# A one-row shift of a tile inside SBUF, as one transfer of 127 rows or as two of 112 and 15

## The chip, the cores and the metric

The kernel runs on one core of one Trainium2 chip. The metric is device time in microseconds (us), the median of several executions. One execution was also profiled; its rows are read further below. A core has five engines that run their own instruction streams in order: PE (TensorE, matrix products), DVE (VectorE), ACT (ScalarE), POOL (GpSimd) and SP (SyncE, which here only waits and issues transfers). Transfers run on 16 DMA engines.

## The reference, cut to what matters

Two decoder layers over 16 sequences of 128 tokens and 256 features, each of six stages followed by a layer norm:

```python
x = _layernorm(x + _L0_attn_ref(x, ...))        # latent attention with rotary tables, causal
x = _layernorm(x + _L0_xattn_ref(ctx, x, ...))  # linear attention against the context
x = _layernorm(x + _L0_ffn_ref(x, ...))         # gated, operands quantized to FP4
x = _layernorm(x + _L1_attn_ref(x, ...))        # causal attention with a second, shifted one
x = _layernorm(x + _L1_xattn_ref(x, ctx, ...))  # softmax attention and an MLP
x = _layernorm(x + _L1_ffn_ref(x, ...))         # operands quantized to FP6
```

The change concerns `_L1_attn_ref`. With `v` the heads of `x` and `y_ar` the result of the ordinary causal attention, it needs the next token's row:

```python
e = v[:, :, 1:, :] - y_ar[:, :, :-1, :]
...
y_ma = jnp.einsum('bhqk,bhkd->bhqd', ma, e)
```

So for every sequence, rows 1 to 127 of `x` have to be brought to partitions 0 to 126.

## The kernel before, in words

One sequence is one tile (128 partitions by 256 features); there are 16 tiles, numbered t = 0 to 15. Buffers exist four times (index b = t mod 4), so tile t + 4 reuses what tile t used. Every stage of every tile is a step, and the order of the steps on each engine is written out by hand in the table `ORDER_AT`: for each engine, stage and tile, a place in that engine's stream. Engines meet through semaphores alone. At any time several tiles are in flight at different stages, and each engine goes through its list strictly in order, so a step that waits holds up all steps behind it on its engine.

Around the change:

- Normed rows of a tile stand in `x_[:, b, :]`. The step `norm` on ACT writes them (line 959, an activation with scale and bias). For the first norm of a tile, `l0_norm`, it first waits for `stored[b]` (line 958): the tile that used this buffer before must have been written to memory.
- SP goes through steps of six kinds: `l0_project` loads a transposed tile into `xtin` (line 688), `l1_turn_x` is the shift (line 702), `x1_mask` loads a mask row (711), `x1_scores` loads context and input of a later tile (721, 724), `f1_norm` stores a finished tile (729), and `f0_down` loads two weights once. Each waits for its semaphores first (line 672 holds the wait of `normed`), then issues.
- In SP's list, `l1_turn_x` of tile 4 has place 24, `f1_norm` of tile 2 place 25, and `l0_project` of tile 7 place 26. Tile 6 uses the buffer of tile 2 (b = 2 for both), so its `l0_norm` waits for that store.
- On DVE, `l1_e` (line 1240) reads the shifted rows in `next_` and waits for `came_next[b]` ahead of it (line 1239).
- On PE, the order at this point is: `f0_up2` of tile 5, `x0_turn_x` of tile 6 (line 1547, the transposition of what `l0_norm` wrote), `l1_project` of tile 4 (24 products), `x0_project` of tile 6 (8), `l1_scores` of tile 4 (line 1432 is the helper that records every product), `x1_keys`, `x0_attend`, `f0_turn_h`, `f0_down`.
- `plan_banks` counts, once and in Python, the order in which PE fills each PSUM bank. `mix` builds four PE steps for each layer and tile, `mix0` to `mix3`, whose transpositions fill four shared banks. The first of them claims the banks and the last one announces them full.

Of the kernel before, what the change touches and what calls it, by code (L numbers as in the profile page):

```python
# [14 lines left out]
P = 128  # L15
# [3 lines left out]
GROUP = 4  # L19
ITERS = TILES // GROUP  # L20
HALF = FFN // 2
FK = (FFN + P - 1) // P
TAIL = FK * P - FFN
GU_TILES = 2 * FFN // P

ALU = mybir.AluOpType
# [275 lines left out]

def plan_banks():

    used, where = [0] * 8, {}
    fills = [(name, BANKS[name]) for name in SETUP_FILLS]
    for stage, t in ORDER["PE"]:
        fills += [(name, BANKS[name]) if stage in SETUP_STAGES else ((stage, t, name), int(BANKS[stage + "." + name][t]))
                  for name in STAGE_FILLS.get(stage, [])]
    for key, k in fills:  # L310
        where[key] = (k, used[k])
        used[k] += 1
    return where


WHERE = plan_banks()
OCCUPANT = {place: key for key, place in WHERE.items()}

# [56 lines left out]
def of_turn(i, b, value):  # L375
    return value(i * GROUP + b)


PLACE = {(engine, step): n for engine in ORDER for n, step in enumerate(ORDER[engine])}
# [8 lines left out]
def decoder_kernel(nc, x, xT, ctxT, mask, cols, rows, const, bconst, c_attn, blocks, wqk, cproj,  # L388
                   x0_w, gate_up, down, l1_w, x1_w, w1, w2, fw, out):
    with ExitStack() as ctx:  # L390
        def sb(name, shape, dt=F32):
            return ctx.enter_context(nc.sbuf_tensor(name, shape, dt))

        def sem(name):
            return ctx.enter_context(nc.semaphore(name))
# [52 lines left out]
        x_ = sb("x_", [P, GROUP, D])  # L448
# [7 lines left out]
        next_ = sb("next_", [P, GROUP, D])  # L456
# [52 lines left out]
        def normed(engine, i, name, b):  # L509

            if name in NEW_X:
                engine.wait_ge(x_new, at("ACT", i, NEW_X, name, b))
            else:
                engine.wait_ge(centered, at("DVE", i, CENTERED, name, b))

        def packed(ap):

            return ap.rearrange("p h d -> p (h d)").rearrange("p (a x d) -> p a x d", a=HEADS // 2, x=4)[:, :, 0:4:3, :]

        def paired(ap):  # L520
            return ap.rearrange("p (a e d) -> p a e d", a=HEADS // 2, e=2)
# [47 lines left out]
        came_next = [sem(f"came_next{b}") for b in range(GROUP)]  # L569
# [16 lines left out]
        def place(i, key):  # L586

            return WHERE[key if i is None else (key[0], i * GROUP + key[1], key[2])]

        def wait_full(eng, i, key):  # L590

            k, n = place(i, key)
            eng.wait_ge(full[k], n + 1)
            return bank[k]

        def wait_empty(eng, i, key):

            k, n = place(i, key)
            eng.wait_ge(empty[k], n + 1)

        def wait_empties(eng, i, keys):

            last = {place(i, key)[0]: key for key in sorted(keys, key=lambda key: place(i, key)[1])}
            for key in last.values():
                wait_empty(eng, i, key)

        def emptied(ins, i, key):
            ins.then_inc(empty[place(i, key)[0]], 1)
# [7 lines left out]
        def came_by(i, first, each):  # L616


            return of_turn(i, 0, lambda t: 16 * (t // GROUP * each + first))
# [5 lines left out]
        def _(sp):  # L625
# [44 lines left out]
            def held():  # L670

                sp.sem_inc(tick, 1)
# [25 lines left out]
            def l1_turn_x(i, b):  # L698

                normed(sp, i, "f0_norm", b)  # L700
                held()
                sp.dma_start(next_[0:P - 1, b, :], x_[1:P, b, :]).then_inc(came_next[b], 16)

            def x1_mask(i, b):
                if there(i, b, 2):
# [20 lines left out]
            def f1_norm(i, b):  # L726
                normed(sp, i, "f1_norm", b)
                held()
                sp.dma_start(out[rows_of(i, b, 0), :], x_[:, b, :]).then_inc(stored[b], 16)

            table = {"l0_project": l0_project, "f0_down": f0_down, "l1_turn_x": l1_turn_x, "x1_mask": x1_mask,
                     "x1_scores": x1_scores, "f1_norm": f1_norm}
            for b in range(GROUP):
# [7 lines left out]
        def _(pool):  # L741

            pool.memset(part_ones[:, :], 1.0 / 32).then_inc(part_set, 1)
            pool.memset(v_[:, :, :, :], 0.0).then_inc(cleared, 1)
            pool.memset(w_dn[0:TAIL, FK - 1, :], 0.0).then_inc(cleared, 1)
            pool.memset(rsq[:, 0:1], EPS).then_inc(cleared, 1)
# [90 lines left out]
        def _(act):  # L837
            def copy(i, key, dst, part=None):

                src = wait_full(act, i, key)[:, :] if part is None else part(wait_full(act, i, key))  # L840
                emptied(act.activation(dst, src, ACT.Copy), i, key)  # L841
# [15 lines left out]
            def turn_up(n0):  # L857
                def f(i, b):
                    for n in (n0, n0 + 1):
                        m = min(2, GU_TILES - 2 * n)  # L860
                        copy(None, f"p_gu{n}", w_gu[:, :, 2 * n * P:(2 * n + m) * P],
# [3 lines left out]
            def turn_down(i, b):  # L865
                for n in range(2):
                    copy(None, f"p_dn{n}", w_dn[:, 2 * n:2 * n + 2, :], lambda t: rows2(t[:, :]))
                copy(None, "p_dn2", w_dn[:, 4, :], lambda t: t[:, 0:D])
                copy(None, "p_dn3", w_dn[TAIL:P, 5, :], lambda t: t[TAIL:P, 0:D])

# [165 lines left out]
        def _(dve):  # L1036
# [197 lines left out]
            def l1_e(i, b):  # L1234
                key = ("l1_back", b, "yb")
                src = wait_full(dve, i, key)
                if i + b == 0:
                    dve.wait_ge(cleared, 5)
                dve.wait_ge(came_next[b], came_by(i, 1, 1))
                emptied(dve.tensor_tensor(packed(e_[:, b % 2, :, :]), paired(next_[:, b, :]), paired(src[:, 0:D]),  # L1240
                                          ALU.subtract), i, key)
                wait_empty(dve, i, key)
                dve.sem_inc(e_done, 1)
# [116 lines left out]
            def x1_keys(i, b):  # L1360
# [14 lines left out]
                **{layer + "_scores": softmax(layer, layer + "_scores", 0) for layer in SCALES},  # L1375
                **{layer + "_peaks": softmax(layer, layer + "_peaks", 2) for layer in SCALES},
                "l0_back": back("l0"), "l1_back": back("l1"), "x1_back": back("x1"), "l1_e": l1_e,
                **{layer + "_inv": inverses(layer) for layer in SCALES},
                "l0_out": residual("l0_out", xb_),
# [23 lines left out]
        def _(pe):  # L1403
            def covered(stage, i, b, name):
                return i is not None and COVERED.get((stage, name), 0) >> (i * GROUP + b) & 1 == 1
# [5 lines left out]
            def need_empties(stage, i, keys):  # L1411
                wait_empties(pe, i, [key for key in keys if not covered(stage, i, key[1], key[0] + "." + key[2])])

            def free(i, key, moved=()):

                k, n = place(i, key)
                need_empties(key[0], i, [m for m in moved if place(i, m)[0] != k])
                if n > 0:
                    if i is None or not covered(key[0], i, key[1], "free." + key[2]):
                        pe.wait_ge(empty[k], n)  # L1420
                    before_ = OCCUPANT[k, n - 1]
                    if before_[0] == "l0_lat" and k < 3:
                        last = WHERE["l0_lat", before_[1], "s3"]
                        if i is None or not covered(key[0], i, key[1], "l0_lat.s3"):
                            pe.wait_ge(empty[last[0]], last[1] + 1)
                return bank[k]

            def filled(ins, i, key):
                ins.then_inc(full[place(i, key)[0]], 1)
# [65 lines left out]
            def turn_up(piece, n0):  # L1495

                def f(i, b):
                    pe.wait_ge(rounded_w, R_STEPS * (list(PIECES).index(piece) + 1))
                    for n in (n0, n0 + 1):
                        m = min(2, GU_TILES - 2 * n)  # L1500
                        dst = free(None, f"p_gu{n}")
# [136 lines left out]
            def mix(layer, n):  # L1638

                def f(i, b):  # L1640
                    keys, r = [(layer + "_mix0", b, f"t{g}") for g in range(4)], BANK_ORDER[n]
                    need_empties(f"{layer}_mix{n}", i, [(layer + "_scores", b, S_BANKS[r])])
                    if n == 0:
                        for key in keys:
                            free(i, key)
                    for c in range(4):
                        at0 = 32 * (4 * r + c)
                        for g in range(4):
                            part = slice(32 * g, 32 * g + 32)
                            ins = pe.transpose(bank[place(i, keys[g])[0]][:, at0:at0 + 32],  # L1650
                                               prob[part, r, c * P:(c + 1) * P], ident[part, part])
                            if (n, c) == (3, 3):
                                filled(ins, i, keys[g])
                return f

# [317 lines left out]
```

## Time and profile before

| | us |
|---|---|
| median of 3 runs | 901.64 |
| lowest and highest | 901.35, 901.85 |
| the profiled execution, its own time | 902.04 |
| span of the profiled execution, first to last instruction | 900.0 |
| mean granted TensorE clock (share of full speed) | 0.991 |
| PE, DVE, ACT, POOL busy | 831.2, 716.5, 635.0, 306.1 |

The profile shows one execution. The span is the stretch from the first to the last instruction; 2.04 us of the execution's own time lie around it, and this execution was 0.40 us slower than the median of the runs. Starts are counted from the beginning of the span. In a waiting row, the name behind the arrow is what ended the wait. A store to memory is `out<-x_`, the shift is `next_<-x_`.

### The profile page before, as it was taken

The numbers are of one execution on the slowest core, as the hardware profiler recorded it, in microseconds if no ns is written. First come the engines' busy times: TensorE is split into PE (matmuls) and PEld (weight loads), VectorE is DVE, ScalarE is ACT, GpSimd is POOL, SyncE is SP. The second block draws the span as 40 slices with busy tenths as digits, with TensorE's granted clock in tenths as the row PEclk, the third lists the DMA queues.
The fourth block names the chain that finished last, engine by engine and source line by source line (L and its number), as shares of the span: only waits on it lengthen the run. The fifth ranks groups of instructions, "written<-read, shape, count | busy, mean of one in ns | idle before, by whom it ended". The sixth has DMA issues, their size and how long they took to land.

```text
span 900.0 us, 29501 instructions
## 1 busy us (share of the span) xinstructions
PE 831.2 (92%) x11904; PEld 657.8 (73%) x11910; DVE 716.5 (80%) x1619; ACT 635.0 (71%) x2507; POOL 306.1 (34%) x554
## 2 busy tenths in 40 slices
PE   4899989999999889999999999999999999899894
PEld 4566667788787676878786876778876777678783
DVE  4998998767878769795878898786877987976756
ACT  2358557688876567879578665888878639689862
POOL 1133341224243423213443433221453452411334
PEclk9999999999999989999999999999999999999997
DMA  9402000001000000000000000001000000000000
GB/s 335 159 13 99 2 7 23 22 2 35 23 17 1 18 4 15 17 19 28 3 17 26 13 8 28 14 11 29 3 28 12 8 7 8 9 7 8 2 8 17
DMA packets 24440, 24.87 MB, mean 28 GB/s; under 512 B 2304, under 2 KB 22640, under 8 KB 24176
## 3 DMA queue, kind: packets, MB, share of 16 engines
q1 hardware_dynamic: 24304, 22.98, 7.9%
q8 instruction: 94, 1.54, 0.7%
q14 instruction: 42, 0.34, 0.1%
HBM read 18.80 MB, written 2.10 MB: 23 GB/s over the span
## 4 chain that ended last, share of the span: by engine, by line
PE 50%; DVE 23%; ACT 13%; issue 5%; POOL 4%; SPq 3%; DMA 2%; DVEq 0%; POOLq 0%; ACTq 0%
PE bank L1432 26%; PE s_tile L1432 17%; ACT prob L910 9%; DVE low L1205 3%; DVE rope_ L1197 2%; DVE ma_ L1341 2%; DVE stats L1143 2%; PE bank L1547 2%; PE bank L1650 2%; PE s_tile L1650 2%; DVE q_top L1087 1%; POOL rstd L767 1%; DVE y_ L1158 1%; DVE q_ L1104 1%; SPq L629 1%
## 5 line engine op out<-in xcount | busy, mean ns | idle before, releaser
L910 ACT ACTIVATE prob<-s_tile,low 128x128 f32<-128x128 f32 x768 | 272.0, 410 | 37.3 <-DVE low L1205 37.1
L910 ACT ACTIVATION_READ_ACCUMULATOR prob<-s_tile,low 128x1 f32 x768 | 192.3, 251 | 0.0
L1205 DVE TENSOR_REDUCE low<-s_tile 128x4 f32<-128x512 f32 x192 | 121.2, 682 | 34.8 <-PE s_tile L1432 33.9
L765 POOL TENSOR_TENSOR var_eps<-mean_var,rsq 128x1 f32<-128x1 f32 x144 | 31.7, 220 | 271.8 <-DVE mean_var L1145 271.5
L767 POOL TENSOR_TENSOR rstd<-var_eps,rsq 128x1 f32<-128x1 f32 x144 | 86.4, 600 | 11.3
L841 ACT ACTIVATE probT<-bank 128x512 f32<-128x512 f32 x119 | 67.4, 626 | 10.2 <-PE bank L1650 9.8
L755 POOL TENSOR_TENSOR xb_<-x_,rowt 128x256 f32<-128x256 f32 x80 | 60.5, 760 | 36.7 <-ACT x_ L959 27.5
L1650 PEld LDWEIGHTS bank<-cst,prob 32*128 32x128 f32 x1904 | 53.4, 137 | 17.3 <-issue 7.2
L1143 DVE BATCH_NORM_STATS2 stats<-y_ 128x6 f32<-128x256 f32 x144 | 61.6, 428 | 5.0
L1650 PE MATMUL bank<-cst,prob 32*128 32x32 f32 x1904 | 60.7, 223 | 5.1 <-DVE y_ L1158 1.7
L959 ACT ACTIVATE x_<-y_,shift,rstd 128x256 f32<-128x256 f32 x64 | 41.0, 644 | 29.9 <-POOL shift L773 24.2
L1432 PE MATMUL bank<-w_gu,xt_ 128*128 128x352 f32 x176 | 57.2, 465 | 0.7 <-ACT xt_ L841 0.6
L1432 PE MATMUL s_tile<-k_,q_ 32*128 32x128 f32 (+1 forms) x1280 | 54.2, 301 | 0.0
L804 POOL TENSOR_TENSOR k_<-q_,q_scale 128x256 f32<-128x256 f32 x32 | 20.5, 641 | 94.9 <-DVE q_ L1104 94.8
L841 ACT ACTIVATE xt_<-bank 128x256 f32<-128x256 f32 x66 | 26.6, 402 | 36.0 <-PE bank L1547 35.7
L1432 PEld LDWEIGHTS s_tile<-k_,q_ 32*128 32x128 f32 x1280 | 44.5, 186 | 7.8 <-issue 7.3
L804 POOL TENSOR_TENSOR ffn_<-ffn_,q_scale 128x704 f32<-128x704 f32 x16 | 22.2, 1386 | 77.7 <-DVE ffn_ L1104 77.7
L1341 DVE TENSOR_TENSOR ma_<-s_tile,cst 128x512 f32<-128x512 f32 x64 | 40.2, 680 | 9.7 <-PE s_tile L1432 9.6
L1650 PE MATMUL s_tile<-cst,prob 32*128 32x32 f32 x1168 | 46.5, 223 | 1.0 <-ACT w_gu L841 0.8
L1650 PEld LDWEIGHTS s_tile<-cst,prob 32*128 32x128 f32 x1168 | 40.8, 137 | 7.3 <-issue 3.9
L1432 PE MATMUL bank<-xt_,w 128*128 128x128 f32 x368 | 45.7, 278 | 0.0
L1432 PEld LDWEIGHTS bank<-w_gu,xt_ 128*128 128x128 f32 x176 | 32.0, 190 | 17.3 <-issue 1.5
(272 smaller groups left out, 2153.7 us busy)
## 6 DMA issues: line engine op xcount, KB each, us to landing
xtin<-in_xT SPq DMA_DIRECT2D x16, 128.0 KB, 2.3
next_<-in_x SPq DMA_DIRECT2D x16, 128.0 KB, 5.0
ct_<-in_ctxT SPq DMA_DIRECT2D x16, 128.0 KB, 4.1
w<-in_w SPq DMA_DIRECT2D x2, 1024.0 KB, 6.4
out<-x_ SPq DMA_DIRECT2D x16, 128.0 KB, 1.7
next_<-x_ SPq DMA_DIRECT2D x16, 127.0 KB
rowt<-in_rows SPq DMA_DIRECT2D x1, 1664.0 KB, 8.7
w<-in_gate_up SPq DMA_DIRECT2D x2, 512.0 KB, 7.3
```

Source lines behind the costliest of these rows:

```text
L755: pool.tensor_tensor(xb_[:, b, :], source(b), term, ALU.add).then_inc(x_biased, 1)
L765: pool.tensor_tensor(var_eps[:, b:b + 1], mean_var[:, b, 1:2], rsq[:, 0:1], ALU.add) .then_inc(eps_in, 1)
L767: ins = pool.tensor_tensor(rstd[:, b:b + 1], var_eps[:, b:b + 1], rsq[:, 1:2], ALU.pow)
L804: pool.tensor_tensor(to(b).rearrange("p (a k) -> p a k", k=block), lev(b).rearrange("p (a k) -> p a k", k=block), long(q_scale[:, b % 2, a ...
L841: emptied(act.activation(dst, src, ACT.Copy), i, key)
L910: ins = act.activation(prob[:, r, c * P:(c + 1) * P], bank[r][:, c * P:(c + 1) * P], ACT.Exp, bias=low[:, b, at0:at0 + 1], accum_out=sums[ ...
L959: act.activation(x_[:, b, :], y_[:, b, :], ACT.Identity, scale=rstd[:, b:b + 1], bias=shift[:, b:b + 1]).then_inc(x_new, 1)
L1143: dve.bn_stats(stats[:, b, :], y_[:, b, :]).then_inc(parted, 1)
L1205: dve.tensor_reduce(low[:, b, 4 * r:4 * r + 4], rows4(src[:, :]), AX_X, ALU.max, negate=True)\
L1341: emptied(dve.tensor_tensor(rows4(ma_[:, r, :]), rows4(src[:, :]), wide(con["below"], 4), ALU.mult), i, ("l1_ma", b, S_BANKS[r]))
L1432: return pe.matmul(dst, lhsT, rhs, start=first, stop=last, **more)
L1650: ins = pe.transpose(bank[place(i, keys[g])[0]][:, at0:at0 + 32], prob[part, r, c * P:(c + 1) * P], ident[part, part])
```

## The change

The shift goes out as two transfers, rows 1 to 112 and rows 113 to 127, both counted on the same semaphore `came_next[b]`; `l1_e` waits for both (32 counts for each tile in place of 16). In `plan_banks` and `mix`, the first and the last of the four `mix` steps are found from the written order in place of being taken as `mix0` and `mix3`. `ORDER_AT` and `BANKS` are not touched.

```diff
+EVEN = 112
...
-    used, where = [0] * 8, {}
+    used, where, mixed = [0] * 8, {}, set()
...
     for stage, t in ORDER["PE"]:
+        if "_mix" in stage and stage[-1].isdigit():
+            stage = stage[:-1] + "0"
+            if (stage, t) in mixed:
+                continue
+            mixed.add((stage, t))
...
                 normed(sp, i, "f0_norm", b)
                 held()
-                sp.dma_start(next_[0:P - 1, b, :], x_[1:P, b, :]).then_inc(came_next[b], 16)
+                for first, last in ((1, EVEN + 1), (EVEN + 1, P)):
+                    sp.dma_start(next_[first - 1:last - 1, b, :], x_[first:last, b, :]).then_inc(came_next[b], 16)
...
-                dve.wait_ge(came_next[b], came_by(i, 1, 1))
+                dve.wait_ge(came_next[b], came_by(i, 2, 2))
...
+                    places = [PLACE["PE", (f"{layer}_mix{m}", i * GROUP + b)] for m in range(4)]
...
-                    if n == 0:
+                    if places[n] == min(places):
...
-                            if (n, c) == (3, 3):
+                            if places[n] == max(places) and c == 3:
```

## Rows read from the trace of the kernel before

**Rows 1.** First part of the page, and the granted clock in 40 slices

```profile
PE 831.2 (92%) x11904; PEld 657.8 (73%) x11910; DVE 716.5 (80%) x1619; ACT 635.0 (71%) x2507; POOL 306.1 (34%) x554
...
PEclk9999999999999989999999999999999999999997
```

**Rows 2.** Chain that ended last, 308 to 318 us: start us, us, what

```profile
308.68 0.64 SPq L702
...
309.44 7.54 DMA out<-x_
...
317.06 0.61 ACT x_ L959
```

**Rows 3.** DMA issues of the page and of short windows: KB each, us to landing

```profile
out<-x_ SPq DMA_DIRECT2D x16, 128.0 KB, 1.7
next_<-x_ SPq DMA_DIRECT2D x16, 127.0 KB
...
out<-x_ SPq DMA_DIRECT2D x1, 128.0 KB, 2.8
...
ct_<-in_ctxT SPq DMA_DIRECT2D x1, 128.0 KB, 7.6
```

**Rows 4.** Timeline of SP's queue: start us, us of the issue

```profile
221.38 0.35 SPq L729 DMA_DIRECT2D out<-x_  x1
...
309.44 1.16 SPq L729 DMA_DIRECT2D out<-x_  x1
...
380.42 0.63 SPq L702 DMA_DIRECT2D next_<-x_  x1
381.24 0.52 SPq L721 DMA_DIRECT2D ct_<-in_ctxT  x1
```

**Rows 5.** Half-microsecond stretches: busy us of each engine, granted clock, DMA share, GB/s

```profile
310.50:311.00 0.50, 0.50 (x3) 0.29 (x2) 0.50 (x3) 0.50 (x2) 0.50 (x1) 1.00 0.07 25
...
312.50:313.00 0.50, 0.44 (x2) 0.00 (x0) 0.24 (x1) 0.00 (x0) 0.00 (x0) 1.00 1.06 310
...
315.50:316.00 0.50, 0.00 (x0) 0.00 (x0) 0.50 (x1) 0.00 (x0) 0.00 (x0) 1.00 0.07 25
...
316.50:317.00 0.50, 0.00 (x0) 0.00 (x0) 0.47 (x2) 0.00 (x0) 0.00 (x0) 0.50 0.07 23
```

**Rows 6.** Timeline of PE: start us, us, line, operation, count [idle before <-releaser]

```profile
311.60 1.35 PE L1432 MATMUL s_tile<-w_gu,xt_ 128*128 128x352 f32 x4
317.72 0.69 PE L1547 MATMUL s_tile<-cst,x_ 128*128 128x128 f32 x2 [4.78 <-ACT x_ L959]
318.20 5.22 PE L1432 MATMUL bank<-xt_,w_l 128*128 128x128 f32 x24
327.13 0.60 PE L1547 MATMUL bank<-cst,ffn_ 128*128 128x128 f32 x4
...
341.63 0.44 PE L1547 MATMUL bank<-cst,l_yt 128*128 128x128 f32 x2 [0.23 <-DVE l_yt L1230]
341.90 2.84 PE L1432 MATMUL bank<-xt_,w_l 128*128 128x128 f32 x24
```

**Rows 7.** Timeline of ACT, DVE and POOL around the stall

```profile
311.01 0.42 ACT L979 ACTIVATE v_<-x_ 128x256 f32<-128x256 f32 x1
317.06 0.60 ACT L959 ACTIVATE x_<-y_,shift,rstd 128x256 f32<-128x256 f32 x1 [5.63 <-DMA out<-x_]
...
316.77 1.82 DVE L1104 SCALAR_TENSOR_TENSOR ffn_<-ffn_ 128x704 f32<-128x704 f32 x2
325.86 1.29 DVE L1205 TENSOR_REDUCE low<-s_tile 128x4 f32<-128x512 f32 x2 [7.27 <-PE s_tile L1432]
...
319.13 1.38 POOL L804 TENSOR_TENSOR ffn_<-ffn_,q_scale 128x704 f32<-128x704 f32 x1
```

**Rows 8.** Shift and its reader, tile 10, the pair closest in time

```profile
595.55 0.64 SPq L702 DMA_DIRECT2D next_<-x_  x1
...
613.82 0.40 DVE L1240 TENSOR_TENSOR e_<-next_,bank 128x256 f32<-128x256 f32 x1
```

## The prediction
> **What bounds the kernel now.** I read the first part of the page, then the chain that ended last, then, for the one odd piece in it, the timelines. PE is busy for 92% of the span and its clock is granted in full in every slice but one inside the run (the slice from 315 to 337.5 us shows 8 in place of 9) and the last [rows 1]. So TensorE's stream and what feeds it set the time; a transfer counts only where an engine stands still for it. The chain shows where that is: among pieces that are nearly all shorter than 6 us, one store, `out<-x_`, takes 7.54 us, from 309.44 to 316.98 us, and what it releases is the activation of line 959 [rows 2]. That is `l0_norm` of tile 6, which waits until tile 2 has been stored. The median store takes 1.7 us [rows 3].
>
> Why is this one late? SP issued the shift of tile 4 at 308.68 us and this store right behind it [rows 2]. From 310.5 us on the DMA share is 0.07, about one engine in sixteen (1/16 = 0.0625). At 312.5 to 313 us all sixteen are busy, which is the store and a load behind it, and then the share is back at 0.07 and stays there up to 317 us, just when the store lands [rows 5]. The shift, 127 rows, runs on one DMA engine, and the part of the store that falls to that engine stands behind it. The store lands 316.98 - 308.68 = 8.30 us after the shift's issue. A second case gives the same length: a context load issued 0.82 us after the shift of tile 6 [rows 4] landed 7.6 us later [rows 3], 8.42 us behind that shift's issue. Nobody waited for that one.
>
> What the store holds up: ACT had finished its previous step at 311.43 us and stood idle for 5.63 us [rows 7]. PE ended `f0_up2` at 311.60 + 1.35 = 312.95 us and stood idle for 4.78 us [rows 6]. Then it ran slowly: the granted clock was 1.00 until 316 us and 0.50 at 316.5 us [rows 5], which is 1.2 GHz instead of 2.4, after PE had done nothing for over 3 us. The 24 products of `l1_project` took 5.22 us there; the same 24 for the next tile took 2.84 us at full clock [rows 6].
>
> **What the change removes, adds and moves.**
>
> *The stall.* On PE three terms go: 4.78 us idle; 5.22 - 2.84 = 2.38 us on the 24 products; 0.69 - 0.44 = 0.25 us on the transposition ahead of them, against one at full clock [rows 6]. Together 7.41 us. Of that the next limits take a little. DVE's step behind the stall, the reduction of line 1205, started at 325.86 us after an idle time of 7.27 us; DVE had worked until 316.77 + 1.82 = 318.59 us on tile 5's quantization, which does not depend on the stall [rows 7]. With PE 7.41 us earlier, DVE could start at 318.45, but is free only at 318.59: 7.25 us earlier. POOL's product of line 804 needs the same DVE work; at 1.38 us [rows 7] it ends at about 320.03 us, so PE's transposition of `ffn_`, at 327.13 us before [rows 6], starts about 7.05 us earlier. I take 7.2 us. All four engines stood still here, so all of them move together and nothing is left behind to eat the gain at this place.
>
> *When does the store land now?* No row shows a shift of 112 or 15 rows. At best each issue costs what an even store costs, 0.35 us [rows 4], at worst 0.64 us like the shift now [rows 2]; with 0.12 us between issues, two pieces take 0.82 to 1.40 us instead of 0.64, so the store is issued 0.18 to 0.76 us later, at 309.62 to 310.20 us. If the pieces spread, it lands between the median of 1.7 us and the 2.8 us of another store [rows 3] after that: 311.3 to 313.0 us. The data ahead of it adds little: the shift holds one engine for about 6 us now (0.07 from 310.5 to past 316), 6 / 127 = 0.05 us for a row, and at 7 rows and one more an engine has 8 x 0.05 = 0.4 us. I take 311.7 us, the median store with the even issue, as no engine's line is then uneven. ACT starts 0.08 us after the landing [rows 2], and PE's transposition follows 0.66 us behind ACT's start [rows 6, 7]: 312.4 us, before PE is done with `f0_up2` at 312.95. So the stall goes entirely. At the late end (313.4 us with the 0.4) PE would wait 1.2 us, and the gain is about 6.0 us. The other end, a store that still lands at 316.98 or later, is a rival below.
>
> By the Trainium skill ("DMA: Bandwidth & Descriptors", the section on why a DMA increments its semaphore by 16) a transfer from this queue runs on the largest number of engines up to 16 that divides its partition count: one for 127, sixteen for 112, fifteen for 15. The share of 0.07 agrees for 127; for the other two no row here shows it.
>
> *Sixteen more issues on SP.* 0.18 to 0.76 us each, 2.9 to 12.2 us of SP's time. Behind them in SP's list stand stores, loads and mask rows. What hides them is SP's own waiting and early issue: besides this store, no engine waits for a transfer once the loads at the start are in. Without that cover every issue would be exposed, up to 12.2 us. I cost them at nothing, apart from the one in the sum above.
>
> *Two transfers for `l1_e`.* The shift now lands some 8 us after its issue, and DVE never waited for it: the closest of the sixteen pairs has 613.82 - 595.55 = 18.3 us between issue and reader [rows 8]. Two pieces that land earlier, or even somewhat later, change nothing; the count to wait for is another constant.
>
> *`plan_banks` and `mix`.* In the written order `mix0` comes first and `mix3` last for every layer and tile (all 48), so the banks and the program of PE stay what they are: 0 us, with nothing to hide.
>
> **The sum.** The profiled execution took 902.04 us, 2.04 us of it around the span of 900.0 us, and it lies 0.40 us above the median of 901.64 us. 902.04 - 7.2 = 894.84 us, and against the median 901.64 - 7.2 = 894.4 us. With the bounds (a gain of 6.0 to 7.4 us) and the runs' spread of 0.25 us, this case alone gives 894.0 to 895.9 us.
>
> **Rivals.**
>
> *Part of it is given back.* The idle time goes, but the 2.4 to 2.6 us of half clock return elsewhere, or a step further on turns out to be held by something that did not move. Against it: ACT, DVE, POOL and PE all stood still for the same store, and transfers are issued in answer to the engines' own steps, so they move too. For it: more than 550 us follow, in a fixed order, and meetings there can fall differently. Keeping 4.78 us gives 901.64 - 4.8 = 896.8 us.
>
> *It does nothing here.* The store is late for another reason, say the memory side is slow at that moment, or the pieces still stand in one engine's line. The time is then 901.6 us, with up to 0.8 us more for the later issue. For it: even pieces of this kind appear nowhere in the trace. Against it: the two cases of 8.3 and 8.4 us behind a shift, and one engine's share of traffic right up to the landing.
>
> A rule of the Trainium skill would give this outcome: "DMA: Bandwidth & Descriptors", in its rules for kernel authors, advises against two transfers to disjoint partition halves, since both would use the same sixteen engines one after the other. It presumes that the single transfer is spread already; the share of 0.07 [rows 5] speaks against that here, and the row decides.
>
> *Slower.* The second issue stands on the path. Place: SP's queue, at loads and stores that are needed as soon as they land. Price: up to 0.76 us at each of sixteen shifts, 12.2 us, so 913.8 us at most if the stall stays too. It passes 1.8 us from the third exposed issue on at the full price, and only if the stall remains; with the stall gone it would take twelve. Against it: no engine but ACT, once, waits for such a transfer now, and 0.76 us is little beside margins like the 18.3 us above.
>
> **How the numbers follow.** A difference of 0.2%, 1.8 us, is about what can be told from no change. The forecast has 0.76, part given back 0.14, nothing 0.07, slower 0.03. Faster by over 0.2%: 0.76 + 0.14 = 0.90; within: 0.07; slower: 0.03. The predicted time is the forecast's, 894.4 us. The range runs from 893.3 us (the whole 7.4 us, the runs' spread, and some 0.7 us for meetings that fall better) to 897.1 us (the second case with the runs' spread); it leaves out the last two cases and a little of the tails.
>
> **What would show it.** In the changed kernel's profile: the wait of line 959 for `out<-x_` gone or under 1 us; that store landing in 1.7 to 2.8 us; no fall of the granted clock between 305 and 330 us; the 24 products at about 2.8 us; DVE's reduction at about 318.6 us; two issues for each shift on SP. The prediction is wrong if the store still lands near 317 us (then it was not the line of one engine), if the wait is gone but the end of the span moves by less than 6 us (then look which later wait has grown), or if `l1_e` starts to wait for `next_`.

## The result, and the profile after

The changed kernel took 894.71 us (median of 4 runs, 894.47 to 897.51), beside 901.75 us (901.35 to 903.59, 4 runs) for the kernel before: a ratio of 0.9923 with a 95% interval of 0.9907 to 0.994. The forecast was 894.4 us. A second measurement gave 894.78 us against 902.64 us, 0.9915 (0.9903 to 0.9927). The profiled execution took 894.73 us with a span of 892.8 us. Lines below the edits have moved by 7 (959 is now 966, 1432 is 1439).

First the page of the changed kernel: spans and granted clock, which answer to [rows 1].

```profile
span 892.8 us, 29523 instructions
PE 829.4 (93%) x11910; PEld 655.4 (73%) x11910; DVE 717.1 (80%) x1619; ACT 635.3 (71%) x2507; POOL 305.4 (34%) x554
...
PEclk9999999999999999999999999999999999999997
```

The slice with an 8 is a 9 now. SP's queue around tile 4's shift, and the landing times of the DMA views (answering to [rows 3, 4]):

```profile
308.17 1.48 SPq L709 DMA_DIRECT2D next_<-x_  x2
309.77 0.48 SPq L736 DMA_DIRECT2D out<-x_  x1
```

```profile
ct_<-in_ctxT SPq DMA_DIRECT2D x16, 128.0 KB, 2.3
out<-x_ SPq DMA_DIRECT2D x16, 128.0 KB, 1.8
next_<-x_ SPq DMA_DIRECT2D x16, 112.0 KB, 2.1
next_<-x_ SPq DMA_DIRECT2D x16, 15.0 KB, 2.0
```

The two pieces land 2.1 and 2.0 us after their issues. The DMA traffic of that moment, in half-microsecond stretches with the DMA share second from the end, as in [rows 5]:

```profile
309.00:309.50 0.50, 0.50 (x3) 0.31 (x2) 0.00 (x0) 0.15 (x1) 0.42 (x2) 1.00 0.12 39
309.50:310.00 0.50, 0.50 (x5) 0.34 (x4) 0.30 (x1) 0.13 (x1) 0.42 (x3) 1.00 0.61 191
310.00:310.50 0.50, 0.50 (x4) 0.29 (x3) 0.50 (x3) 0.50 (x3) 0.50 (x1) 1.00 0.10 31
...
312.50:313.00 0.50, 0.50 (x6) 0.50 (x6) 0.47 (x1) 0.21 (x1) 0.50 (x1) 1.00 0.00 0
```

The shift passes as a short burst at 0.61 at 309.5 to 310 us. The share of 0.07 that stood ahead of the store's landing is gone, and at 312.5 to 313 us it is 0.00. The timelines of ACT, PE, DVE and POOL (answering to [rows 6, 7]):

```profile
310.50 0.42 ACT L986 ACTIVATE v_<-x_ 128x256 f32<-128x256 f32 x1
311.66 0.60 ACT L966 ACTIVATE x_<-y_,shift,rstd 128x256 f32<-128x256 f32 x1 [0.75 <-DMA out<-x_]
...
311.08 1.35 PE L1439 MATMUL s_tile<-w_gu,xt_ 128*128 128x352 f32 x4
312.32 0.44 PE L1554 MATMUL s_tile<-cst,x_ 128*128 128x128 f32 x2
312.59 2.84 PE L1439 MATMUL bank<-xt_,w_l 128*128 128x128 f32 x24
...
319.59 0.66 PE L1554 MATMUL bank<-cst,ffn_ 128*128 128x128 f32 x4 [0.21 <-POOL ffn_ L811]
...
316.25 1.82 DVE L1111 SCALAR_TENSOR_TENSOR ffn_<-ffn_ 128x704 f32<-128x704 f32 x2
317.99 1.28 DVE L1212 TENSOR_REDUCE low<-s_tile 128x4 f32<-128x512 f32 x2
...
318.15 1.39 POOL L811 TENSOR_TENSOR ffn_<-ffn_,q_scale 128x704 f32<-128x704 f32 x1 [5.08 <-DVE ffn_ L1111]
```

ACT waits 0.75 us for the store instead of 5.63. PE goes from `f0_up2` into the transposition without a stop that the profile shows, at full clock, and the 24 products take 2.84 us instead of 5.22. DVE goes from its quantization into the reduction without a stop. The chain that ended last no longer has a transfer in it here; it now goes through DVE's quantization and POOL:

```profile
316.25 0.90 DVE ffn_ L1111
317.18 0.90 DVE ffn_ L1111
318.08 0.07 issue
318.15 1.40 POOL ffn_ L811
319.54 0.04 issue
```

The profiled executions reach tile 4 at times up to 2.6 us apart, so I compare places counted from the issue of tile 4's shift. From there to DVE's reduction it was 325.86 - 308.68 = 17.18 us before and is 317.99 - 308.17 = 9.82 us after: 7.36 us gained at this place. To the end of the span it was 591.32 us and is 584.63 us: 6.69 us gained. The 0.67 us between the two can't be told from scatter: from DVE's reduction to the end it is 574.14 us before and 574.81 us after, and 573.73 to 574.80 us in the other ten profiled executions of this document. The changed execution reached the shift 0.51 us sooner, which makes up the 7.2 us between the spans. This is no effect of the cuts, as the kernel without any cut reaches it just as early (308.25 us, in the run with the edits of `plan_banks` and `mix` alone); that the spans differ by just the 7.2 us of the forecast is in part luck.

### The profile page after: what moved, and what is told of

Same layout as the page of the kernel before. It is cut to its first block, busy times and chain, and to the rows that moved or that the text cites. A ratio compares the mean times of both kernels' runs of the same rounds, so it can differ in the third digit from the quotient of the medians.

```text
span 892.8 us, 29523 instructions
## 1 busy us (share of the span) xinstructions
PE 829.4 (93%) x11910; PEld 655.4 (73%) x11910; DVE 717.1 (80%) x1619; ACT 635.3 (71%) x2507; POOL 305.4 (34%) x554
## 4 chain that ended last, share of the span: by engine, by line
PE 51%; DVE 24%; ACT 11%; issue 5%; POOL 4%; SPq 2%; DMA 1%; DVEq 0%; POOLq 0%
PE bank L1439 27%; PE s_tile L1439 17%; ACT prob L917 8%; DVE low L1212 3%; DVE rope_ L1204 2%; DVE ma_ L1348 2%; PE bank L1554 2%; DVE stats L1150 2%; PE bank L1658 2%; DVE q_top L1094 2%; PE s_tile L1658 1%; POOL rstd L774 1%; DVE y_ L1165 1%; DVE q_ L1111 1%; DVE ffn_ L1111 1%
```

## The experiments

The theory: 127 rows stand in the line of one DMA engine, ahead of tile 2's store, at one place of the run. The first three rivals to tell apart are that every shift gives a little, that the cut as such helps, and that the number of rows doesn't matter. `cuts(t)` returns the two pieces for t = 4 and the whole for the others; `l1_e` counts accordingly.

**Only tile 4's shift cut.**

```diff
-                for first, last in ((1, EVEN + 1), (EVEN + 1, P)):
+                for first, last in cuts(i * GROUP + b):
```

> Only the shift of tile 4 goes out as 112 and 15 rows; the other fifteen stay one transfer. Theory (the 127 rows stand in one DMA engine's line ahead of tile 2's store, and that costs time at this one place): the whole gain, 894.7 us, within 1 us. Rival (each of the sixteen shifts gives a little): a sixteenth of 7 us, so about 901.3 us.

Measured: 895.12 us, ratio 0.9927 (0.9908 to 0.9947). The whole gain comes from one of the sixteen shifts.

**All shifts cut but tile 4's** (`t != 4` in the same place).

> All shifts but tile 4's are cut in two. Theory (one place): the stall stays as it was, 901.7 us, within 1 us. Rival (each shift gives a little): 15/16 of 7 us, about 895.2 us.

Measured: 902.74 us, ratio 1.0002 (0.9991 to 1.0012): fifteen cuts, nothing. The median lies 0.04 us beyond the 1 us that I had allowed around 901.7; the kernel before stood at 901.88 us on that chip. Timeline of ACT in the kernel with the fifteen cuts:

```profile
318.96 0.60 ACT L971 ACTIVATE x_<-y_,shift,rstd 128x256 f32<-128x256 f32 x1 [5.70 <-DMA out<-x_]
```

**No cut, the store ahead of the shift** (in the kernel before).

```diff
-        ... l1_turn_x=(6, 7, 11, 15, 24, 28, ...), f1_norm=(16, 23, 25, 29, ...)
+        ... l1_turn_x=(6, 7, 11, 15, 25, 28, ...), f1_norm=(16, 23, 24, 29, ...)
```

> Nothing is cut: in SP's list the store of tile 2 changes places with the shift of tile 4, so that it goes out first (the old kernel otherwise). Theory (only the order of these two in one line matters): the store lands before 306 us, the stall goes, 894.5 us, within 1.5 us. Rival (the cut itself gives the time, for instance by a shorter shift for its reader): 901.7 us.

Measured: 894.72 us, ratio 0.9921 (0.9905 to 0.9937). SP's queue, then ACT and PE, in that kernel:

```profile
305.63 0.34 SPq L729 DMA_DIRECT2D out<-x_  x1
310.62 0.63 SPq L702 DMA_DIRECT2D next_<-x_  x1
...
313.36 0.60 ACT L959 ACTIVATE x_<-y_,shift,rstd 128x256 f32<-128x256 f32 x1
...
314.93 2.84 PE L1432 MATMUL bank<-xt_,w_l 128*128 128x128 f32 x24
```

The store goes out 5 us ahead of the shift; ACT waits for nothing, and nobody waits for the slow shift. The store is issued at 305.63 us, so it did not land before 306 us as I had written; this execution came to the place 1.94 us later than the one before (shift at 310.62 in place of 308.68 us). Exchanging two numbers in the written order gives the same time as the cut.

**Other cuts: 113 and 14, 97 and 30, 61 and 66.**

```diff
-EVEN = 112
+EVEN = 113        # 97 and 61 in the other two
```

> Two transfers as in the change, but cut at 113 and 14 rows; 113 has no divisor but itself and 1. Theory (113 rows again stand in one engine's line): the store lands about 0.6 us earlier than in the old kernel, the half clock comes back, 901 us, between 900.3 and 901.9. Rival (two smaller transfers are quicker whatever their row counts): 894.7 us.

> Cut at 97 and 30 rows. Theory (97 rows in one line, 4.75 us): PE waits some 3.3 us; if the granted clock holds, 898.0 us, if it falls as in the old kernel, 2.5 us more, 900.5 us. Rival (row counts do not matter): 894.7 us.

> Cut at 61 and 66 rows. Theory (61 rows in one engine's line, 0.05 us each, so 3.0 us; the store lands about 3.2 us earlier than in the old kernel): PE waits some 1.6 us, the clock holds, so 894.7 + 1.5 = 896.2 us, between 895.5 and 897. Rival (row counts do not matter): 894.7 us.

Measured: 902.91 us, ratio 1.0009 (0.9999 to 1.0019) for 113; 900.45 us, ratio 0.9986 (0.9971 to 1.0002) for 97; 897.26 us, ratio 0.9947 (0.993 to 0.9963) for 61. PE in the kernels with 113, with 97 and with 61 rows, one fence each:

```profile
319.11 0.69 PE L1554 MATMUL s_tile<-cst,x_ 128*128 128x128 f32 x2 [4.22 <-ACT x_ L966]
319.60 4.90 PE L1439 MATMUL bank<-xt_,w_l 128*128 128x128 f32 x24
```

```profile
318.85 0.69 PE L1554 MATMUL s_tile<-cst,x_ 128*128 128x128 f32 x2 [3.81 <-ACT x_ L966]
319.33 5.33 PE L1439 MATMUL bank<-xt_,w_l 128*128 128x128 f32 x24
```

```profile
315.88 0.44 PE L1554 MATMUL s_tile<-cst,x_ 128*128 128x128 f32 x2 [1.61 <-ACT x_ L966]
316.15 2.84 PE L1439 MATMUL bank<-xt_,w_l 128*128 128x128 f32 x24
```

One row more in the first piece, 113 for 112, and the stall is back; fewer rows in the piece without divisors, and it shrinks with them. Counted from the shift's issue, ACT starts 8.38 us later with 127 rows, 7.83 with 113, 7.41 with 97 and 5.22 with 61. So smaller transfers as such are not the point: 113 + 14 is no larger than 112 + 15. With 61 rows only the idle time is left (1.61 us; 1.6 was expected) and the clock held. With 97 and 113 the clock fell and the 24 products took nearly twice their time; with 97, PE stood idle for 3.81 us, where I had written 3.3.

Two totals lie outside what I wrote: 902.91 us for 113 (above 900.3 to 901.9; the kernel before stood at 901.88 us on that chip) and 897.26 us for 61 (above 895.5 to 897, before: 901.39 us). In the profiles the surplus lies ahead of the place: the kernel with 113 rows issues tile 4's shift at 310.63 us, 1.95 us later than the kernel before, and takes 590.67 us from there to the end in place of 591.32, 0.65 us less, about the 0.6 us of the theory. With 61 rows it is 310.01 us and 585.89 us, 1.26 us more than in the changed kernel. The last section shows what goes with the delay ahead of the place.

The number of engines can be read off too. The DMA view of a short window counts packets. The first line below has the store alone, in the kernel that sends it first: 128 packets for its rows, 16 under 512 B and one of another queue. I read the small ones as one from each engine that took part. The other two lines have tile 4's shift, the store and the load behind it, in the kernel before and in the changed one:

```profile
DMA packets 145, 0.15 MB, mean 49 GB/s; under 512 B 16, under 2 KB 144, under 8 KB 144
DMA packets 545, 0.40 MB, mean 40 GB/s; under 512 B 33, under 2 KB 544, under 8 KB 544
DMA packets 574, 0.39 MB, mean 78 GB/s; under 512 B 63, under 2 KB 574, under 8 KB 574
```

Less 16 each for the store and the load (with the store sent first, shift and load together leave 17), 1 is left for the 127 rows, and 31 (16 and 15) for the pieces of 112 and 15. The same windows of the other kernels leave 15 for 113 and 14 rows (1 and 14), 16 for 97 and 30 (1 and 15) and 12 for 61 and 66 (1 and 11).

**Four pieces, 48, 48, 16 and 15.**

```diff
-                for first, last in ((1, EVEN + 1), (EVEN + 1, P)):
+                for first, last in ((1, 49), (49, 97), (97, 113), (113, P)):
...
-                dve.wait_ge(came_next[b], came_by(i, 2, 2))
+                dve.wait_ge(came_next[b], came_by(i, 4, 4))
```

> Four pieces of 48, 48, 16 and 15 rows in place of 112 and 15: 32 more issues on SP. Theory (in the changed kernel the store now lands just in time, so a later issue of it shows once, at tile 2, and nowhere else): the store is issued 1.2 us later, PE waits about 1.1 us there, 895.8 us. Rival (issues are exposed at many shifts): 1.2 us at several of the sixteen, 898 us or more. Rival (issues are hidden throughout): 894.7 us.

Measured: 895.81 us, ratio 0.9931 (0.9916 to 0.9946). SP and PE in that kernel:

```profile
310.37 2.69 SPq L709 DMA_DIRECT2D next_<-x_  x4
...
315.74 0.44 PE L1554 MATMUL s_tile<-cst,x_ 128*128 128x128 f32 x2 [1.12 <-ACT x_ L966]
```

Four issues take 2.69 us instead of 1.48, and PE waits 1.12 us for what it got just in time with two. The delay shows at this place, where DVE's reduction comes 11.00 us after the shift's issue in place of 9.82 (table below). The 32 extra issues of all sixteen shifts cost nothing behind it that can be seen: from the reduction to the end of the span it is 573.73 us, the shortest of all profiles. As that rest happens to be so short, the shift stands 584.73 us ahead of the end, beside 584.63 in the changed kernel, so this one profile doesn't carry the delay to the end; the median of 895.81 us does.

**The edits of `plan_banks` and `mix` alone**, with the shift as one transfer and one count (the two other hunks undone).

> The edits of plan_banks and mix alone, the shift as one transfer of 127 rows. Theory (the written order gives the same banks and the same program): 901.7 us, within 0.5 us. Rival (they change the program): anything else.

Measured: 902.25 us, ratio 1.0005 (0.9995 to 1.0015); ACT's wait for the store is 5.62 us in its profile. These edits do nothing, as expected; the median itself lies 0.05 us beyond the half microsecond.

The same place in all profiles, in us from the issue of tile 4's shift to DVE's reduction, worked out from the timelines of DVE and SP:

| kernel | ACT waits | PE waits | 24 products | shift to reduction |
|---|---|---|---|---|
| before | 5.63 | 4.78 | 5.22 | 17.18 |
| all but tile 4 cut | 5.70 | 4.84 | 5.14 | 17.16 |
| `plan_banks` and `mix` alone | 5.62 | 4.77 | 4.73 | 16.67 |
| 97 and 30 | 4.66 | 3.81 | 5.33 | 16.40 |
| 113 and 14 | 5.08 | 4.22 | 4.90 | 16.30 |
| 61 and 66 | 2.46 | 1.61 | 2.84 | 11.50 |
| four pieces | 1.97 | 1.12 | 2.84 | 11.00 |
| only tile 4 cut | 0.80 | 0 | 2.84 | 9.83 |
| the change | 0.75 | 0 | 2.84 | 9.82 |
| store first, no cut | 0 | 0 | 2.84 | 9.81 |

**Two weight loads moved back at the start.** In five of the profiled executions the granted clock falls early too, at 33 to 39 us, behind a wait of PE for the reload of `xtin`. This version of the changed kernel was to remove that wait, and with it the spread between executions. The changed kernel ran again beside it.

```diff
-            load("l1_w", w_l1[:, :, :], by_rows(l1_w))
-            load("x1_w", w_x1[:, :, :], by_rows(x1_w))
...
                     sp.dma_start(xtin[:, b % 2, :, :], xT_v[:, :, rows_of(i, b, 2)]).then_inc(came_xT[b % 2], 16)
+                    if i + b == 0:
+                        load("l1_w", w_l1[:, :, :], by_rows(l1_w))
+                        load("x1_w", w_x1[:, :, :], by_rows(x1_w))
```

> The changed kernel (112 and 15 rows), and in the start two weight loads of 1 MB each move behind the first reload of the transposed input, which now stands behind them. Theory (the spread between executions of one kernel, up to 3 us, comes from PE's wait of 1.3 to 2.7 us for that reload at 31 to 33 us, after which the granted clock fell in some executions): that wait and the fall go, the executions lie within 1 us of each other, and the median is 893 us, between 892 and 894.2. Rival (the spread has another cause): the executions still differ by 2 to 3 us. Rival (DVE sets the start, not PE): the wait goes and the median stays at 894.7 us.

> The changed kernel as it is, beside the one above on the same chip, with more executions. Theory: 894.7 us at the fastest third, some executions 1 to 3 us above it, 0.992 of the old kernel.

Measured: 895.44 us (894.83 to 901.09, 6 runs), ratio 0.9933 (0.9912 to 0.9954), and 894.78 us (894.30 to 896.35, 5 runs) for the changed kernel. PE in the version with the loads moved:

```profile
33.90 1.13 PE L1440 MATMUL s_tile<-w_v,xtin 128*128 128x256 f32 x4 [1.55 <-DMA xtin<-in_xT]
```

Neither the median of 893 us nor executions within 1 us of each other came of it: the wait is still there with 1.55 us, and one execution took 901.09 us. But it is a wait for another reload. SP's queue and PE ahead of it:

```profile
22.42 0.38 SPq L692 DMA_DIRECT2D xtin<-in_xT  x1
22.85 0.61 SPq L635 DMA_DIRECT2D w_l<-in_l_w  x1
23.51 0.90 SPq L635 DMA_DIRECT2D w_x<-in_x_w  x1
28.15 0.37 SPq L692 DMA_DIRECT2D xtin<-in_xT  x1
...
31.32 1.03 PE L1440 MATMUL s_tile<-w_v,xtin 128*128 128x256 f32 x4
```

The first reload now goes out ahead of the two loads, and PE starts its four products at 31.32 us without a wait; in the kernel before, they waited until 33.26 us. The four products behind them wait for the second reload. It is issued at 28.15 us, still behind the two loads, and lands 5.70 us later. So the edit freed one reload of two. Whether these loads hold up the second one, and whether the wait makes the spread, was not tried, as the wait was not removed.

## Why the prediction was right, step by step

- *One place decides.* Right, and shown from both sides: cutting tile 4's shift alone gives everything, cutting the other fifteen gives nothing, and sending the store first gives everything without a cut.
- *127 rows on one engine.* Right, by the packet counts above. The rule of the Trainium skill ("DMA: Bandwidth & Descriptors", the section on why a DMA increments its semaphore by 16), by which the row count's divisors decide, fits every cut tried: 112 and 15 pass at once, 113, 97 and 61 don't, and the counts are those of the divisors. The rule against two transfers to disjoint halves (the Trainium skill, "DMA: Bandwidth & Descriptors", rules for kernel authors) would have given 901.6 us; with 894.71 us measured it doesn't carry over to this shift, whose one transfer isn't spread. A row takes a little less than the 0.05 us that I had estimated: from 315 to 316 us, 24 packets of 1 KB pass in the kernel before, 0.042 us each.
- *The three terms on PE.* 4.78 us idle, 2.38 us and 0.25 us of half clock went as written: 0 us, 2.84 us and 0.44 us in the profile. With 61 rows the idle time stands alone, without the clock terms.
- *What is late next.* DVE was to start its reduction as soon as it was free, and does; PE's transposition of `ffn_` was to wait for POOL and start 7.05 us earlier, and counted from the shift it is 327.13 - 308.68 = 18.45 us before and 319.59 - 308.17 = 11.42 us after, 7.03 us. At the reduction 7.36 us were gained (7.25 expected). That I had given back nothing behind it fits, as far as scatter lets one tell: the 0.67 us missing at the end lie within the 1.1 us by which that rest differs among the profiles.
- *The later issue of the store.* Here the step was mis-sized. I put the two pieces at 0.82 us, 1.40 us at most; they take 1.48 us, and the store is issued 1.60 us behind the shift's issue instead of 0.76. That is 0.84 us later, above my upper bound of 0.76. It lands 1.8 us after its issue, 3.41 us after the shift's, where I had taken 3.0. PE still hardly waited: ACT ended at 312.26 us, and PE began at 312.32, 1.24 us after the start of the four products ahead of it, where it is 1.19 us with the store sent first. The margin I had put at about half a microsecond is used up to the last 0.05 us. That the stall goes entirely was right by this margin and not by the sum, and the four pieces, whose store goes out another 1.21 us later, show 1.12 us of waiting.
- *Issues on SP, `l1_e`, `plan_banks`.* Right: no engine waits for a transfer behind the cut shifts, and `l1_e` doesn't wait for `next_`.

## What to carry to other kernels

When one transfer in a profile lands several times later than its like, look at what the same queue issued just before it, and at the DMA share over that time: a share that stays at 0.07 of 16 engines was one transfer on one engine here, and the count of packets under 512 B in that window agreed. Whoever waits may then be helped by spreading the transfer in front or by letting the late one go first; here both gave the same 7 us, and the second costs no instruction. Price a stall of TensorE with what comes behind it, too: a third of this one was half clock after the wait.

## What the runs showed that I had not expected

The executions of one kernel spread over 1.7 to 6.3 us, where the three of the kernel before had lain within 0.5 us: 19 executions of the kernel before on one chip lay between 899.60 and 903.77 us, the ten with 97 and 30 rows between 897.76 and 903.53 us. The slowest of these ten was the profiled one, and the granted clock fell in it three times, twice well ahead of tile 4. Stretches of that execution, columns as in [rows 5]:

```profile
32.00:36.00 4.00, 2.78 (x9) 2.26 (x10) 3.90 (x8) 0.66 (x2) 0.73 (x1) 0.83 0.03 8
36.00:40.00 4.00, 4.00 (x54) 1.67 (x52) 0.94 (x2) 0.80 (x2) 0.00 (x0) 0.75 0.00 0
76.00:80.00 4.00, 4.00 (x61) 3.14 (x56) 2.35 (x5) 2.18 (x10) 0.00 (x0) 0.63 0.00 0
318.00:319.00 1.00, 0.15 (x1) 0.15 (x2) 0.93 (x3) 0.60 (x1) 0.13 (x1) 0.50 0.01 3
```

The first fall follows a wait of 2.67 us for the reload of `xtin`. In the profiled execution of the kernel before, that wait was 1.71 us and the clock stayed at 1.00. The twelve profiles show where most of their own spread arises. In six of them the clock falls to 0.50 for about 3 to 4 us early on: at 33 to 39 us with the fifteen cuts, the store first, 113, 97 and four pieces, and at 73 to 79 us with 61 and once more with 97. These six issue tile 4's shift at 310.01 to 310.79 us, the other six at 308.17 to 308.94 us. As an estimate, 3 to 4 us at half clock hold PE back by 1.5 to 2 us, which is about the difference. From DVE's reduction to the end, all twelve take 573.73 to 574.81 us.

The five falls at 33 to 39 us follow waits for the reload of 2.66 to 3.45 us. The wait alone doesn't decide: with only tile 4 cut it was 2.77 us and the clock held. Why the reload is late by different amounts stays open, and so does what makes the clock fall in one execution and not in another.
